# Biases read from PSUM by ScalarE, and the down weights copied by VectorE, in the loop over sorted tiles

## What was changed

On ScalarE, each 128x512 activation becomes four of 128x128, which read the up sums in PSUM and take their bias as a column of a per-partition table. Two tables are made ahead of the loop, one for Exp and one for Relu. In step s ScalarE now takes tile s-1 in place of s-2, and waits for the up matmuls themselves. VectorE no longer writes u_at; it copies the down weights at that place, after it reads the expert's number from a table. PE waits for ScalarE's activations before it reuses an up bank, and for VectorE's copy before the down matmuls.

```diff
--- before.py
+++ after.py
@@ -100,7 +100,8 @@
             tile_e = moe_sb("tile_e", [P, NT], I32)
             token = moe_sb("token", [P, NT], I32)
             goes_to = moe_sb("goes_to", [P, NT], I32)
-            biasT = moe_sb("biasT", [P, NT, M1])
+            bias_e = moe_sb("bias_e", [P, NT, M1])
+            bias_r = moe_sb("bias_r", [P, NT, M1])
             biT = moe_sb("biT", [E * M1, P])
             bo_fold = moe_sb("bo_fold", [E, D])
 
@@ -181,7 +182,7 @@
         FIRST = {}
         for name, shared, count in (
             ("bc_up", "w_upper", 1), ("bc_rem", "diag_ready", HI), ("sp_log", "omega_sp", 1),
-            ("t_mm", "l_mm", HI * NG), ("cnt_mm", "vt_mm", NG), ("lst_mm", "vv_mm", NG), ("bt_mm", "dots_mm", 2 * NG), ("wo_cp", "z_silu", 2 * HI), ("ebo_mm", "hk_mm", NG),
+            ("t_mm", "l_mm", HI * NG), ("cnt_mm", "vt_mm", NG), ("lst_mm", "vv_mm", NG), ("bt_mm", "dots_mm", 2 * NG), ("ebo_mm", "hk_mm", NG),
             ("xt_ev", "l_ev", HI * NG), ("bt_ev", "lam_done", HI * NG), ("ebo_ev", "v2_ev", HI * NG),
             ("u_add", "w_done", NG), ("oh_rdy", "nb_done", NG), ("a1_rdy", "k_in", 3 * NG), ("lst_rdy", "rvv_done", NG),
             ("eid_rdy", "wc_done", NG), ("oh2_rdy", "vv_read", NG), ("sel_rdy", "hk_lo", NG), ("y_ev", "u_done", 3 * NG),
@@ -1008,28 +1009,26 @@
             wait(act, "ebo_mm", 1)
             sc.copy(bo_fold[:], bank(0)[0:E, 0, 0:D]).then_inc(S["ebo_ev"], 1)
             wait(act, "bt_mm", 2)
-            sc.copy(biasT[:].rearrange("p a m -> p (a m)"), bank(4)[:, 0, 0:NT * M1]).then_inc(S["bt_ev"], 1)
-
-            wait(act, "eid_rdy", 1)
-            for s in range(NT + 2):
-                i = s - 2
+            sc.activation(bias_e[:].rearrange("p a m -> p (a m)"), bank(4)[:, 0, 0:NT * M1], ACT.Identity, bias=log_la[:, 0:1])
+            sc.mul(bias_r[:].rearrange("p a m -> p (a m)"), bank(4)[:, 0, 0:NT * M1], SELU_L).then_inc(S["bt_ev"], 1)
+            wait(act, "bt_ev", 2)
+
+            for s in range(NT + 1):
+                i = s - 1
                 if i >= 0:
-                    wait(act, "u_add", i + 1)
+                    act.wait_ge(S["up1_mm"], i + 1)
                     if i >= 2:
                         act.wait_ge(S["hid1"], i - 1)
-                    sc.activation(e_at(i), u_at(i), ACT.Exp, bias=log_la[:, 0:1])
-                    sc.activation(r_at(i), u_at(i), ACT.Relu, scale=SELU_L).then_inc(S["act1"], 1)
+                    for m in range(M1):
+                        u, cols = bank(2 + i % 2)[:, 0, m * P:(m + 1) * P], slice(m * P, (m + 1) * P)
+                        sc.activation(e_at(i)[:, cols], u, ACT.Exp, bias=bias_e[:, i, m:m + 1])
+                        ins = sc.activation(r_at(i)[:, cols], u, ACT.Relu, scale=SELU_L, bias=bias_r[:, i, m:m + 1])
+                    ins.then_inc(S["act1"], 1)
                 if s < NT:
                     wait(act, "t_mm", s + 1)
                     if s >= 4:
                         act.wait_ge(S["up1_mm"], s - 3)
                     sc.copy(xT_at(s), bank(s % 2)[:, 0, 0:P]).then_inc(S["xt_ev"], 1)
-                i = s - 1
-                if 0 <= i < NT:
-                    e = act.value_load(tile_e[0:1, i:i + 1], min_val=0, max_val=E - 1)
-                    if i >= 4:
-                        act.wait_ge(S["down1"], i - 3)
-                    sc.copy(wo_now[:, i % 4, :], wo[:, bass.ds(e * H1, H1)]).then_inc(S["wo_cp"], 1)
 
 
         @block.vector
@@ -1687,11 +1686,10 @@
             for s in range(NT + 3):
                 i = s - 1
                 if 0 <= i < NT:
-                    dve.wait_ge(S["up1_mm"], i + 1)
-                    if i >= 2:
-                        dve.wait_ge(S["act1"], i - 1)
-                    v.tensor_tensor(u_at(i).rearrange("p (m n) -> p m n", m=M1), bank(2 + i % 2)[:, 0, :].rearrange("p (m n) -> p m n", m=M1),
-                                    biasT[:, i].unsqueeze(2).broadcast_to([P, M1, P]), ALU.add).then_inc(S["u_add"], 1)
+                    e = dve.value_load(tile_e[0:1, i:i + 1], min_val=0, max_val=E - 1)
+                    if i >= 4:
+                        dve.wait_ge(S["down1"], i - 3)
+                    v.tensor_copy(wo_now[:, i % 4, :], wo[:, bass.ds(e * H1, H1)]).then_inc(S["u_add"], 1)
                 i = s - 2
                 if 0 <= i < NT:
                     dve.wait_ge(S["act1"], i + 1)
@@ -2262,13 +2260,13 @@
                     wait(pe, "xt_ev", i + 1)
                     wait(pe, f"wi_in{i % 4}", 16 * (i // 4 + 1))
                     if i >= 2:
-                        wait(pe, "u_add", i - 1)
+                        pe.wait_ge(S["act1"], i - 1)
                     for m in range(M1):
                         ins = mm(bank(2 + i % 2)[:, 0, m * P:(m + 1) * P], wi[:, i % 4, m * P:(m + 1) * P], xT_at(i), start=True, stop=True)
                     ins.then_inc(S["up1_mm"], 1)
                 i = s - 3
                 if i >= 0:
-                    wait(pe, "wo_cp", i + 1)
+                    wait(pe, "u_add", i + 1)
                     pe.wait_ge(S["hid1"], i + 1)
                     if i >= 2:
                         wait(pe, "y_ev", i - 1)
```

## The program it belongs to

```python
def _ffn(x, wi, bi, wo, bo):
    return jax.nn.selu(x @ wi + bi) @ wo + bo
gate_logits = _ffn(xf, gate_wi, gate_bi, gate_wo, gate_bo)
topv, topi = jax.lax.top_k(gate_logits, K)
topv = topv / jnp.sum(topv, axis=-1, keepdims=True)
onehot = (topi[..., None] == jnp.arange(E)).astype(x.dtype)
w = jnp.einsum('nk,nke->ne', topv, onehot)
h = jax.nn.selu(jnp.einsum('nh,ehf->enf', xf, exp_wi) + exp_bi[:, None, :])
out_e = jnp.einsum('enf,efh->enh', h, exp_wo) + exp_bo[:, None, :]
out = jnp.einsum('enh,ne->nh', out_e, w)
```

## Where the time went without the edit

| what | value |
|---|---|
| median of three runs | 940.57 us |
| the profiled execution's own time | 940.01 us |
| its span | 938.3 us |
| mean granted TensorE clock | 0.966 |
| PE busy over the span | 801.4 us (85%) |
| VectorE (DVE) busy | 771.5 us (82%) |
| ScalarE (ACT) busy | 522.6 us (56%) |
| GpSimd (POOL) busy | 491.6 us (52%) |
| activation Exp, L1020, 128x512, x39, mean | 722 ns |
| activation Relu, L1021, 128x512, x39, mean | 614 ns |
| copy of xT, L1026, 128x128 from PSUM, x39, mean | 250 ns |
| copy of the down weights, L1032, 128x512, x39, mean | 618 ns |
| bias add on VectorE, L1693, 128x512, x39, mean | 689 ns |
| h on VectorE, L1700, 128x512, x39, mean | 684 ns |
| y on VectorE, L1704, 128x128, x32 of 39, mean | 343 ns |
| gather, L635, x39, mean | 1014 ns |
| scatter, L640, x32 of 39, mean | 1068 ns |

### Profiler output for the unedited kernel

The page is one execution under the profiler, slowest core; times in us unless marked ns, Lnnn a source line. Parts: engine busy times, 40 slices in busy tenths (PEclk is TensorE's granted clock), DMA queues, the critical chain, the costliest instruction groups (busy, mean ns, idle before and its releaser), DMA issues.

```text
span 938.3 us, 14667 instructions
## 1 busy us (share of the span) xinstructions
PE 801.4 (85%) x5061; PEld 575.2 (61%) x5061; DVE 771.5 (82%) x1419; ACT 522.6 (56%) x960; POOL 491.6 (52%) x490
## 2 busy tenths in 40 slices
PE   7958777777797999999999877788999898999881
PEld 6433232322265888887866555586766677888871
DVE  6689999999988589999847988886999979767663
ACT  5966766666638635554374232215665683078771
POOL 5358999999962021222238833456444310077773
PEclk9968999999999999999999889999999999999996
DMA  7000000000000031323000000000000040196554
GB/s 207 1 0 1 0 1 1 0 1 0 0 1 1 17 110 63 108 78 107 1 1 1 1 0 1 1 1 1 2 1 25 25 110 26 30 151 168 159 130 157
DMA packets 36739, 39.67 MB, mean 42 GB/s; under 512 B 5131, under 2 KB 28697, under 8 KB 35898
## 3 DMA queue, kind: packets, MB, share of 16 engines
q1 hardware_dynamic: 34170, 33.62, 11.8%
q0 software_dynamic: 2496, 5.12, 3.5%
HBM read 30.86 MB, written 7.86 MB: 41 GB/s over the span
## 4 chain that ended last, share of the span: by engine, by line
PE 38%; DVE 20%; issue 5%; POOL 5%; ACT 5%; DMA 2%; POOLq 0%; ACTq 0%; DVEq 0%
PE ps L1751 10%; PE ps L1925 3%; PE ps L1744 3%; POOL y_rows L640 2%; PE ps L1999 2%; PE ps L2132 2%; DVE small L1520 2%; DMA G<-xn_rows,token 2%; PE ps L2267 2%; POOL G L635 1%; DVE G L1523 1%; PE ps L2078 1%; PE ps L1729 1%; DVE R L1481 1%; PE ps L1799 1%
## 5 line engine op out<-in xcount | busy, mean ns | idle before, releaser
L1751 PE MATMUL ps<-xhl,whl 128*128 128x512 f32 x576 | 143.0, 398 | 6.4 <-ACT G L701 2.6
L1751 PEld LDWEIGHTS ps<-xhl,whl 128*128 128x128 f32 x576 | 107.2, 190 | 30.5 <-issue 6.7
L476 POOL TENSOR_TENSOR R<-G,R 128x1024 f32<-128x1024 f32 x43 | 100.8, 2359 | 26.9 <-ACT R L707 20.6
L1189 DVE TENSOR_TENSOR_SCAN R<-ps,R 128x1024 f32<-128x1024 f32 x43 | 97.6, 2278 | 5.5 <-POOL R L485 5.5
L749 ACT ACTIVATE ps<-G,negAb,negA 128x508 f32<-128x508 f32 x128 | 95.0, 779 | 2.6 <-DVE R L1189 2.6
L1778 PE MATMUL ps<-bc,sel 96*128 96x512 bf16 x128 | 47.2, 396 | 51.5 <-ACT LN L714 22.1
L1799 PE MATMUL ps<-R,ident 128*128 128x512 f32 x172 | 82.7, 603 | 0.0
L707 ACT COPY R<-ps 128x512 f32<-128x512 f32 x64 | 37.4, 584 | 70.8 <-PE ps L1778 70.8
L1778 PEld LDWEIGHTS ps<-bc,sel 96*128 96x128 bf16 x128 | 12.5, 99 | 104.6 <-ACT LN L714 35.8
L821 ACT ACTIVATE G<-ps 128x512 f32<-128x512 f32 x72 | 42.9, 598 | 56.7 <-PE ps L1751 56.5
L440 POOL TENSOR_TENSOR rstd<-small,mhalf 128x4 f32<-128x4 f32 x24 | 25.6, 1068 | 85.9 <-DVE small L1050 85.9
(11 more groups left out here) (376 smaller groups left out, 2146.1 us busy)
## 6 DMA issues: line engine op xcount, KB each, us to landing
R<-in_exp_wi_dram SPq DMA_DIRECT2D x39, 256.0 KB, 3.6
G<-cw_by_expert SPq DMA_DIRECT2D x6, 1024.0 KB, 4.7
ew<-in_w_dram SPq DMA_DIRECT2D x24, 128.0 KB, 2.2
y_rows<-zeros SPq DMA_DIRECT2D x1, 2048.0 KB, 9.3
xn_rows<-LN SPq DMA_DIRECT2D x8, 256.0 KB
G<-in_exp_wo_dram SPq DMA_DIRECT2D x8, 256.0 KB, 4.6
G<-y_rows SPq DMA_DIRECT2D x4, 512.0 KB, 5.7
X<-in_x_dram SPq DMA_DIRECT2D x4, 256.0 KB, 4.2
```

What stands on the lines that cost most here:

```text
L476: gp.tensor_tensor(halves(dBu[i % 3]), duT[:, :, gcols(i // NS)], Bsb[:, i % 4:i % 4 + 1, :].broadcast_to([P, HI, GT]), ALU.mult).then_inc ...
L1189: v.tensor_tensor_scan(hst[i % 3], bank(2 * j, 2).rearrange("p h n -> p (h n)"), dBu[i % 3], 0.0, ALU.mult, ALU.add).then_inc(S["scanned"], 1)
L1751: ins = mm(mix(out) if n == N_WIN1 else out, whl[:, wslot(n), i, m * P:(m + 1) * P], rhs, start=k == 0, stop=k == 2)
```

## Timing with the edit

The kernel now needs 4.6% more time.

The changed kernel took 983.95 us, the median of 10 runs, against 941.13 us for the kernel before in 10 runs of its own; the ratio is 1.046, with a 95% interval of 1.042 to 1.050. The profiled executions span 981.6 and 938.3 us, 43.3 us apart.

What follows compares the result with a forecast made beforehand. A ring of ScalarE's copy, PE's up matmuls and ScalarE's activations bounds the kernel: 39 tiles at 3.55 us make 138, with ends 142 against 99.3, about 43 more: 984 us, 8 chances in 10 between 966 and 1012.

Steps and rivals of the forecast that it cites:

- the step that carried the forecast: ScalarE's new order: applying tile s-1 before copying xT of tile s closes a ring with PE, about 43 us more.
- a ring of 3.55 us a tile: Sorted-tile loop: eight activations 2.0, copy 0.25, up matmuls to their reader 1.19, hand-offs 0.1, above every engine's own work.
- The loop: 39 sorted tiles, first transpose to last scatter's transfer: 142 us forecast against 99.3 before.
- What lies outside the 39 periods: Ends of the sorted-tile loop: 0.6 us ahead and 3.4 behind (h, down, y, scatter), an estimate.
- the price of one narrow activation in a row: ScalarE: an activation shows 0.36 us but the next instruction starts 0.25 after it, so eight take about 2.0 us.
- The way to no loss: Rival: ScalarE's small activations start 0.15 us apart, ring 2.7 us, about 943 us; chance of within 1% was 0.05.
- The clock: Risk on PE, working some 2.2 of 3.55 us: if the clock falls, the ring passes 4 us, over 1000 us.
- VectorE's copy off the path: VectorE gets the weight copy from ScalarE in place of its bias add, claimed to lie off the path; no size given.

## Looking back

### Why the prediction was right

**The main cause of the result, and the step that carried the forecast.** The change made ScalarE take the activations of tile s-1, not s-2, before it copies the transposed tile s. The up matmuls of s need that copy, and the next activations need those matmuls, so each tile's copy, matmuls and activations run one after another. In the trace of the changed kernel ScalarE waits 50.5 us for the up matmuls in all 39 tiles, and PE 46.7 us for the copy. With the copy alone moved back ahead of the activations the kernel took 942.74 us, 0.5% over the kernel before; with the new order alone put into the kernel before it took 976.28 us, 4.0% over it. The order is the cause.

**The sum.** Forecast was a ring of 3.55 us a tile: 2.0 for eight activations, 0.25 for the copy, 1.19 from the matmuls' start to their reader and 0.1 for hand-offs. Measured are 2.02, 0.37 for copy and hand-off together, and 1.19: 3.58. The loop was forecast at 142 us and took 143.8, and the kernel at 984 us and took 983.95. That the two meet this closely is partly luck, since small terms cancel. The ring was 0.03 us a tile longer than forecast, 1.2 us in 39 tiles. Two periods at half clock, forecast only as a risk, added 1.8 us. What lies outside the 39 periods was forecast at 4.0 us and is some 2.5, and the stage began 1.25 us earlier than in the trace of before.

**The activations.** The forecast took the distance between starts, 0.25 us, and not the duration, 0.36 us, as the price of one narrow activation in a row. The row that it came from shows one activation of 128x120 with the read of its accumulator behind it, and no second activation, so that eight in a row would keep that distance was an assumption. It held: in the changed kernel they last 0.36 to 0.41 us and start 0.25 us apart. With 0.38 as the price, the ring would have come out at 4.6 us and the kernel near 1025 us (an estimate: 39 x 4.6 + 4 = 183 us of loop for 99), about 40 us too slow. The Trainium skill, ScalarE: Activation LUTs, section "Rules for kernel authors", budgets about 0.3 us for an activation with a bias column plus 0.83 ns an element, which at 128 columns makes 0.41 us, an estimate. The trace agrees with that for the duration, and not for the distance. The Trainium skill, Perfetto Trace Analysis, section "Optimizing Scalar/DVE Operations", puts ScalarE's overhead for an access to PSUM at about 51 ns of engine time, and says that the recorded latency is about twice that, as its second half overlaps with the next instruction. That neighbours overlap is what the trace shows; the size is not: 0.25 us less 128 elements at 0.83 ns leaves 144 ns, an estimate that takes the time of an element from the section named first.

**The way to no loss.** The strongest rival was a ring of 2.7 us, with narrow activations 0.15 us apart, at about 943 us. They start 0.25 us apart, so it did not come about, and its price was too low: 2.7 us is not within GpSimd's pace, which is 2.57 us for a gather and a scatter, and by the forecast's own sum it makes 39 x 2.7 + 4 = 109 us for 99.3, about 950 us. With two wide activations in place of the eight, and the biases left out, the ring was 2.58 us and the kernel took 947.65 us, 9.3 us or 1.0% more than before, where 39 x 2.58 + 4 would make some 5 more. A ring even just as long as the pace of another engine costs something, since no tile can then be quicker, and the kernel before had periods as short as 1.81 us in its first half.

**The clock.** Forecast was PE at some 2.2 of 3.55 us, with a risk that the granted clock falls and the time passes 1000 us. It fell, but for some 10 us only. From 828 to 830 us PE did nothing and the granted clock read 0.58 in the mean, then 0.50, the lower of its two levels (1.2 GHz). In the two tiles before, PE had only a transpose and the up matmuls to do in a period, since the down matmuls start two steps later. The down matmuls joined at about 832 us, the clock was back at 1.00 from 839 us and stayed there until 960, with PE busy 13.19 of 20 us from 880 to 900. The cost was two periods of 4.49 us in place of 3.57.

**What was taken off the engines brought nothing.** VectorE lost a 0.69 us add and got a 0.42 us copy, and ScalarE lost a 0.62 us copy. The forecast put VectorE's copy off the path, and it stayed there; the work saved was not on it either: after the change VectorE's scaling of y waits for PE and GpSimd's scatter waits for VectorE, 46.0 us in 32 tiles.

### What to carry to other kernels

Before merging two steps of a software pipeline, write down what each engine does in one step, in order, and look for a ring: an engine that reads in step s what another made from something that it wrote itself at the end of step s-1. The pace is then the sum round the ring, whatever each engine's load; here none was over 73% busy in any 20 us from 840 to 960, at 3.58 us a tile. Issuing the copy that feeds the other engine ahead of the long work cuts such a ring without one instruction more or less. Here the slack came from that order and not from the buffer between the bias add and the activations: without the buffer and with the copy ahead the kernel was 0.5% slower than before, with the buffer and the copy behind 4.0%.

### What the runs showed of the hardware that was not expected

Eight activations of 128 columns with a bias column each, from PSUM, start 0.25 us apart, and two of 512 columns start 0.58 and, ahead of the copy, 0.48 us apart. So four narrow ones (1.00 us) cost about 1.7 times the wide Exp, which has a bias column too, and 2.1 times the wide Relu, which has none; not four times and not the same.

A copy of 128x512 of float32 from SBUF to SBUF took 0.42 us on VectorE and 0.62 us on ScalarE. The 128x128 copy from PSUM that follows an activation with a bias column is recorded as 0.31 us, and after a Relu without one as 0.24 to 0.27; the up matmuls start 0.37 us after its start in the changed kernel, 0.29 in the kernel before with the new order alone, and 0.32 with the two wide activations.
